# Masked attention over 200 items for 512 users: values stored in another order, cut in other pieces, and the context turned by one transpose

## The diff under test

Value tiles are stored as eighths, halves, whole blocks (before: whole blocks, eighths, halves). The first tile of each block is weighed in the order of before (whole blocks, then the rest), the second with eighths and halves first. The last tile's pieces are now 18 blocks (1,152 KB), 20 (1,280 KB), 8 (512 KB) and 4 (256 KB) of 128 columns; before they were 16, 16, 10 and 8. The two picking matmuls become one transpose of the whole 128 x 128 context; VectorE multiplies it by a parity mask where ScalarE made a plain copy, and W_value, stacked twice over 128 partitions, adds the two parities up in the projection. The mask is built by VectorE in four small fills; GpSimd's three instructions for `pick` are gone.

```diff
-    CUTS = (N_FULL * VB // 2, N_FULL * VB, (N_FULL + EIGHTHS_T + N_HALF // 2) * VB, VCOLS)
+    HALF_AT = EIGHTHS_T * VB
+    FULL_AT = HALF_AT + N_HALF * VB
+    CUTS = (0, 5, 7, PAIRS_T)
...
-                        for c, end in enumerate(CUTS):
+                        for c, cut in enumerate(CUTS):
+                            end = FULL_AT + cut * GRP * VB
...
-            def turn_context(n):
-                act.wait_ge(s_context_t, n + 1)
-                nc.scalar.copy(context_t[:], ps_context_t).then_inc(s_context_t_copied, 1)
...
+            for e in range(2):
+                nc.vector.memset(own_parity[e * D:(e + 1) * D, :, e], 1.0).then_inc(s_parity, 1)
+                nc.vector.memset(own_parity[e * D:(e + 1) * D, :, 1 - e], 0.0).then_inc(s_parity, 1)
...
+            def keep_own(n):
+                if n == 0:
+                    dve.wait_ge(s_parity, 4)
+                else:
+                    dve.wait_ge(s_project, n)
+                dve.wait_ge(s_context_t, n + 1)
+                nc.vector.tensor_tensor(context_t[:], ps_context_t, own_parity[:].rearrange("p i e -> p (i e)"),
+                                        ALU.mult).then_inc(s_context_t_copied, 1)
...
             for n in range(NBLK):
+                if n > 0:
+                    keep_own(n - 1)
                 shift(n)
...
             def weigh(n, s):
                 in_pieces = n == NBLK - 1 and s == NT - 1
...
+                    for k in range(PAIRS_T):
+                        weigh_full(s, k)
                     pe.wait_ge(s_sta_rest, 3 * (n + 1))
...
+                    last = weigh_rest(s)
+                else:
+                    if in_pieces:
+                        pe.wait_ge(s_value_piece[0], 16)
+                    weigh_rest(s)
+                    for k in range(PAIRS_T):
+                        if in_pieces and k in CUTS:
+                            pe.wait_ge(s_value_piece[CUTS.index(k) + 1], 16)
+                        last = weigh_full(s, k)
                 last.then_inc(s_value_used, 1)
...
-                nc.tensor.matmul(ps_context_t, context[:, 0, :], pick[:, 0, :], start=True, stop=False)
-                nc.tensor.matmul(ps_context_t, context[:, 1, :], pick[:, 1, :], start=False, stop=True) \
-                    .then_inc(s_context_t, 1)
+                nc.tensor.transpose(ps_context_t, context[:], ident[:]).then_inc(s_context_t, 1)
...
-                nc.tensor.matmul(ps_project, context_t[:], w_value_t[:], start=True, stop=True).then_inc(s_project, 1)
+                nc.tensor.matmul(ps_project, context_t[:], w_value_twice[:], start=True, stop=True).then_inc(s_project, 1)
...
-        "values": np.concatenate([full, eighth, half], axis=2),
+        "values": np.concatenate([eighth, half, full], axis=2),
```

More of the change, by code:

```diff
@@ L64, in masked_attention_kernel @@
         targets_sb = sb("targets_sb", [D, B])
-        w_value_t = sb("w_value_t", [D, D])
+        w_value_twice = sb("w_value_twice", [P, D])
         w_both = sb("w_both", [D, 2 * D])
@@ L71, in masked_attention_kernel @@
         own_pair = sb("own_pair", [P, PAIRS, 2])
-        pick = sb("pick", [P, 2, P])
+        own_parity = sb("own_parity", [P, PAIRS * GRP, 2])
         sta_query = sb("sta_query", [P, GRP, PAIRS, PITCH])
@@ L85, in masked_attention_kernel @@
         inv_sum = sb("inv_sum", [P, NBLK])
-        context = sb("context", [P, 2, D])
-        context_t = sb("context_t", [D, P])
+        context = sb("context", [P, 2 * D])
+        context_t = sb("context_t", [P, P])
         result = sb("result", [P, NBLK, D])
@@ L99, in masked_attention_kernel @@
         ps_w_both = ps_small[0:D, 256:256 + 2 * D]
-        ps_context_t = ps_small[0:D, 0:P]
+        ps_context_t = ps_small[:, 0:P]
         ps_project = ps_small[:, P:P + D]
@@ L113, in masked_attention_kernel @@
         s_ident = sem("s_ident")
-        s_pick = sem("s_pick")
+        s_parity = sem("s_parity")
         s_own = sem("s_own")
@@ L181, in _ @@
             nc.gpsimd.memset(sta_half[:], 0.0).then_inc(s_half_zero, 1)
[L183 to L188, removed]
             for n in range(NBLK):
@@ L201, in _ @@
             act.dma_start(mask_sb[:], mask_rows).then_inc(s_mask, 16)
-            act.dma_start(w_value_t[:], w_value_cols).then_inc(s_w_value, 16)
+            act.dma_start(w_value_twice[:], w_value_cols).then_inc(s_w_value, 16)
             act.wait_ge(s_both, 1)
@@ L247, in _ @@
                 if n > 0:
-                    turn_context(n - 1)
                     finish(n - 1)
@@ L253, in _ @@
                     place_odd_queries(n + 1)
-            turn_context(NBLK - 1)
             finish(NBLK - 1)
@@ L311, in take_context @@
                     dve.wait_ge(s_context_t, n)
-                nc.vector.tensor_copy(context[:], ps_context[:, 0:VB].rearrange("p (e d) -> p e d", e=2)) \
-                    .then_inc(s_context, 1)
+                nc.vector.tensor_copy(context[:], ps_context[:, 0:VB]).then_inc(s_context, 1)
+            def keep_own(n):
[6 more added lines that the diff above has]
+                                        ALU.mult).then_inc(s_context_t_copied, 1)
             place_even_queries(0)
@@ L325, in _ @@
                 take_context(n)
+            keep_own(NBLK - 1)
         @block.tensor
@@ L368, in turn_weights, with weigh_full, weigh_rest @@
                     .then_inc(s_turn_rest, 1)
+            def weigh_full(s, k):
+                for g in range(GRP):
+                    c = FULL_AT + (k * GRP + g) * VB
+                    last = nc.tensor.matmul(
+                        ps_context[g * GU:(g + 1) * GU, 0:VB], window(sta_full, PITCH, g, s * PAIRS_T + k),
+                        value_ring[:, s, c:c + VB], start=s == 0 and k == 0,
+                        stop=s == NT - 1 and k == PAIRS_T - 1)
+                return last
+            def weigh_rest(s):
+                for k in range(EIGHTHS_T):
+                    g = s * EIGHTHS_T + k
+                    nc.tensor.matmul(ps_context[g * GU:(g + 1) * GU, 0:VB],
+                                     sta_eighth[:, g].rearrange("p i e -> p (i e)"),
+                                     value_ring[:, s, k * VB:(k + 1) * VB], start=False, stop=False)
+                for k in range(HALVES_T):
+                    for g in range(GRP):
+                        c = HALF_AT + (k * GRP + g) * VB
+                        last = nc.tensor.matmul(
+                            ps_context[g * GU:(g + 1) * GU, 0:VB], window(sta_half, PITCH_H, g, s * HALVES_T + k),
+                            value_ring[:, s, c:c + VB], start=False, stop=False)
+                return last
             def weigh(n, s):
                 in_pieces = n == NBLK - 1 and s == NT - 1
-                if in_pieces:
-                    pe.wait_ge(s_value_piece[0], 16)
-                else:
+                if not in_pieces:
                     pe.wait_ge(s_value[s], 16 * (n + 1))
@@ L379, in weigh @@
                         pe.wait_ge(s_context, n)
[L380 to L387, removed]
@@ L388, in weigh @@
-                if s == 0:
-                    pe.wait_ge(s_sta_rest, 3 * (n + 1))
[L390 to L405, removed]
+                    for k in range(PAIRS_T):
+                        weigh_full(s, k)
@@ L406, in weigh, with turn_context @@
+                    pe.wait_ge(s_sta_rest, 3 * (n + 1))
+                    last = weigh_rest(s)
[7 more added lines that the diff above has]
+                        last = weigh_full(s, k)
                 last.then_inc(s_value_used, 1)
-            def pick_context(n):
-                if n == 0:
-                    pe.wait_ge(s_pick, 2)
+            def turn_context(n):
@@ L430, in _ @@
                     if n > 0 and s == 0:
-                        pick_context(n - 1)
+                        turn_context(n - 1)
                     if n > 0 and s == NT - 1:
@@ L436, in _ @@
                     weigh(n, s)
-            pick_context(NBLK - 1)
+            turn_context(NBLK - 1)
             project(NBLK - 1)
@@ L465 @@
         "targets": target.T,
-        "w_value_cols": np.asarray(inputs["L0_rec_W_value"]).T,
+        "w_value_cols": np.concatenate([np.asarray(inputs["L0_rec_W_value"]).T] * 2, axis=0),
         "mask_rows": mask.reshape(NBLK, P, L).transpose(1, 0, 2),
         "keys": k,
-        "values": np.concatenate([full, eighth, half], axis=2),
+        "values": np.concatenate([eighth, half, full], axis=2),
     }
```

## The computation

```python
q = target_key @ W_target.T                                   # (512, 64)
k = einsum('bld,ed->ble', item_keys, W_item)                  # (512, 200, 64)
v = einsum('bld,ed->ble', item_values, W_value)
scores = einsum('bd,bld->bl', q, k) / sqrt(64)
scores = scores + -1e8 * (1 - mask)
w = softmax(scores, axis=1)
out = einsum('bl,bld->bd', w, v)                              # (512, 64)
```

## Baseline

| | before |
|---|---|
| median of 3 runs | 137.28 us |
| the profiled execution's own time | 138.12 us |
| its span in the trace | 135.6 us |
| mean granted TensorE clock | 0.835 |
| PE / PEld busy | 57% / 41% of the span |
| DVE / ACT / POOL busy | 8% / 6% / 5% |
| mean DMA rate | 393 GB/s over the span |
| share of DMA in the chain that ended last | 69% (PE 25%) |

### One profiled run, no edit

How to read it: one execution, slowest core, us unless ns; L and a number is a source line. 1 busy time by engine, 2 the same in 40 slices (tenths; PEclk the granted TensorE clock), 3 DMA queues, 4 the chain that set the end, 5 groups by cost and what they waited for, 6 DMA issues and landing times.

```text
span 135.6 us, 2901 instructions
## 1 busy us (share of the span) xinstructions
PE 76.9 (57%) x1354; PEld 54.9 (41%) x1354; DVE 11.4 (8%) x38; ACT 8.3 (6%) x26; POOL 6.3 (5%) x18
## 2 busy tenths in 40 slices
PE   0002299739180493959262492959371494947982
PEld 0000165419180252629161361629271252616971
DVE  5000000330000000022000000022000000022000
ACT  0300000030000000040000000040000000030001
POOL 7700000010000000010000000010000000010000
PEclk9999999986998568686999869595999559595599
DMA  5999999999999999999999999999999999999700
GB/s 136 458 383 384 393 422 417 440 385 476 398 446 415 438 428 408 468 408 438 405 455 420 423 450 393 453 423 426 426 432 435 423 438 423 428 385 412 308 20 10
DMA packets 3707, 53.32 MB, mean 393 GB/s; under 512 B 1009, under 2 KB 1073, under 8 KB 1521
## 3 DMA queue, kind: packets, MB, share of 16 engines
q1 hardware_dynamic: 2736, 52.43, 91.6%
q10 hardware_dynamic: 960, 0.72, 1.6%
HBM read 53.02 MB, written 0.13 MB: 392 GB/s over the span
## 4 chain that ended last, share of the span: by engine, by line
DMA 69%; PE 25%; ACT 1%; issue 1%; ACTq 1%; DVE 0%; POOL 0%; DVEq 0%
DMA key_ring<-keys 39%; DMA value_ring<-values 20%; PE ps_scores L351 13%; DMA targets_sb<-targets 10%; PE ps_context L385 6%; PE ps_context L403 3%; PE ps_query L428 1%; PE ps_small L422 1%; PE ps_query L335 1%; PE ps_context L395 0%; ACT result L240 0%; ACT expd L223 0%; ACTq L199 0%; PE ps_turn_rest L365 0%; PE ps_small L412 0%
## 5 line engine op out<-in xcount | busy, mean ns | idle before, releaser
L351 PE MATMUL ps_scores<-key_ring,sta_query 128*32 128x200 f32 x512 | 36.8, 466 | 21.2 <-DMA key_ring<-keys 20.7
L351 PEld LDWEIGHTS ps_scores<-key_ring,sta_query 128*32 128x32 f32 x512 | 22.1, 152 | 34.7 <-DMA key_ring<-keys 22.2
L385 PE MATMUL ps_context<-value_ring,sta_full 128*32 128x128 f32 x512 | 21.4, 335 | 12.7 <-DMA value_ring<-values 12.6
L385 PEld LDWEIGHTS ps_context<-value_ring,sta_full 128*32 128x32 f32 x512 | 18.2, 138 | 15.7 <-DMA value_ring<-values 14.9
L403 PE MATMUL ps_context<-value_ring,sta_half 128*32 128x128 f32 x256 | 11.0, 291 | 0.0
L403 PEld LDWEIGHTS ps_context<-value_ring,sta_half 128*32 128x32 f32 x256 | 8.8, 116 | 0.4 <-DMA value_ring<-values 0.2
L330 PE MATMUL ps_small<-w_query_sb 64*64 64x128 f32 x2 | 0.7, 444 | 10.6 <-DMA w_query_sb<-w_query 10.6
L194 POOL COPY half_twice<-expd 128x128 f32<-128x128 f32 x4 | 1.4, 348 | 113.9 <-ACT expd L223 113.9
L278 DVE TENSOR_TENSOR biased<-ps_scores,mask_bias 128x200 f32<-128x200 f32 x4 | 1.5, 366 | 51.5 <-PE ps_scores L351 51.5
L235 ACT COPY context_t<-ps_small 64x128 f32<-64x128 f32 x4 | 1.0, 258 | 75.5 <-PE ps_small L413 75.5
L361 PE MATMUL ps_turn_full<-ident,expd 128*128 128x128 f32 x4 | 1.3, 322 | 6.1 <-ACT expd L223 6.1
(11 more groups left out here) (37 smaller groups left out, 30.2 us busy)
## 6 DMA issues: line engine op xcount, KB each, us to landing
key_ring<-keys SPq DMA_DIRECT2D x8, 3200.0 KB, 25.6
value_ring<-values SPq DMA_DIRECT2D x7, 3200.0 KB, 27.3
value_ring<-values SPq DMA_DIRECT2D x2, 1024.0 KB, 24.2
value_ring<-values SPq DMA_DIRECT2D x1, 640.0 KB, 26.3
value_ring<-values SPq DMA_DIRECT2D x1, 512.0 KB, 27.0
mask_sb<-mask_rows ACTq DMA_DIRECT2D x1, 400.0 KB, 22.1
targets_sb<-targets ACTq DMA_DIRECT2D x1, 128.0 KB, 14.2
out<-result ACTq DMA_DIRECT2D x4, 32.0 KB, 9.8
```

The source lines that it names most:

```text
L351: last = nc.tensor.matmul(ps_scores[g * GU:(g + 1) * GU, 0:L], window(sta_query, PITCH, g, s * PAIRS_T + k), key_ring[:, s, c:c + KB], sta ...
L385: nc.tensor.matmul(ps_context[g * GU:(g + 1) * GU, 0:VB], window(sta_full, PITCH, g, s * PAIRS_T + k), value_ring[:, s, c:c + VB], start=s ...
```

## Forecast, written ahead of the run

DMA was taken to set the pace up to 128.6 us, TensorE to be nearly the limit at the end; 0.10 + 0.26 - 0.03 = 0.33 us off 137.28 gave 136.95, say 136.9 us, range 136.3 to 137.7.

## Timing with the edit

New time over old: 0.9938, so faster.

| | before | after |
|---|---|---|
| median of 15 runs each | 137.63 us | 136.87 us |
| lowest to highest | 137.07 to 138.66 | 136.37 to 137.37 |
| ratio to before | | 0.9938, 95% interval 0.9917 to 0.9959 |
| the profiled execution's own time | 138.12 us | 137.14 us |
| its span in the trace | 135.6 us | 135.3 us |

Faster by 0.76 us by the medians, 0.85 us by the ratio (0.0062 x 137.66, the mean of before). The spans of the two profiled executions differ by 0.24 us (time less what lies outside), their times by 0.98 us. So the pair of traces holds less than half of the gain, and the rest has to be looked for outside the span: before the first or behind the last record.

A forecast was written before the change was run, and what follows sets the result against it.

The forecast's parts named there:

- a sum of -0.33 us: Closing chain: 0.10 for the last piece + 0.26 for the transpose - 0.03 for the multiply, taken from 137.28 us.
- The closing chain: After the value sum: transpose for two picking matmuls saves 0.26 us, multiply for copy costs 0.03; projection and scaling unchanged.
- The last piece: End of the last value tile: four matmuls instead of eight save 0.19 us if it arrives late; 0.1 us taken.
- The cap: Last tile: with TensorE already behind, the smaller last piece can save no more than the 0.17 us gap.
- the start and the first three blocks: Up to the last block: these stay as they are, since DMA sets the pace and turned contexts have slack.
- the DMA queue set the pace: Span up to 128.6 us: DMA moves 405 GB/s at a share of 0.99, unaltered by the change.
- The clock as the strongest way to a slower end: Last tile at half clock: 50 matmuls cost 4.8 us instead of 2.4, about 139.3 us; slower by over 1%: 0.05.

The follow-up runs named there:

- the turn changed alone: Against before: only the context's turn changed (transpose, parity mask, stacked weights), order and pieces of the value tiles as before; median 137.07 us, ratio 0.9965.
- the tiles alone: Against before: only the new order and pieces of the value tiles, the two picking matmuls and the copy kept; median 137.24 us, ratio 0.9974.

## Review

### Why the prediction was right on the time and short on the gain

The time, 136.9 us, was met (136.87), and so were the direction and the range (136.3 to 137.7; faster, by less than 1%). But the forecast was a sum of -0.33 us, and the gain is 0.76 us by the medians and 0.85 by the ratio (0.56 to 1.14). The figure was met by luck: 0.33 was taken from a median of three runs, 137.28, where 15 runs gave 137.63 for the same kernel. From 137.63 the same sum gives 137.30 us, 0.43 us above what was measured.

The gain has no single cause; it is the sum of four parts. Two shorten the end of the span by 0.21 us each, and two, which the forecast didn't have, take about 0.3 us off the time outside the span. That it summed the traced chain alone is the largest miss of the prediction.

- **The closing chain, 0.21 us.** The forecast was 0.26 us off for one transpose in place of two picking matmuls and 0.03 on for the multiply, 0.23 us in all. Measured: 1.88 to 1.67 us between the context's copy and the final scaling, and 0.19 us in the mean span with the turn changed alone. The transpose took 0.34 us in the chain, the two matmuls 0.66; the multiply took 0.30, the copy 0.27, and it started 0.10 us behind the transpose, where the copy had started 0.02 us behind the second matmul. This step was right in mechanism and nearly in size.
- **The last piece, 0.21 us where it is waited for.** The forecast was 0.1 us: four matmuls less behind the landing would save 0.19 us if the piece came late, but TensorE was taken to be behind already, so that no more than the gap of 0.17 us that the trace showed before the piece could be saved. This term was mis-sized. From the last landing to the end of the sum 0.69 us pass with eight matmuls and 0.48 us with four, and in most executions of both kernels that landing is waited for: it was in seven of the nine traces of kernels with all their matmuls, and with twelve matmuls of the tile ahead left out of the kernel of before the time stayed at 137.63 us against 137.67. The gap of 0.17 us belongs to one execution, in which TensorE had the half clock (0.50 to 0.54 granted) from 124.5 to 128.6 us. In another one with the same pieces it had the full clock and waited 1.05 us for the last piece. The cap did hold in the traced execution of after, where TensorE had no gap before the last piece and was some 0.19 us behind it (an estimate from the last packet of values, at 130.32 us); its sum ended just 0.03 us earlier than in before. With a last piece of eight blocks again, and all else as after the change, the ratio was 0.9965 in place of 0.9938, and the new order of the tiles as such brought nothing that shows.
- **ScalarE's program, 0.21 us outside the span.** Not in the forecast. Moving the context's copy to VectorE leaves 58 instructions on ScalarE in place of 62. With four one-column copies added where ScalarE idles, and all else as after the change, the time outside the span was 1.97 us (1.90 to 2.06); without them it is 1.76 (1.68 to 1.85). After the change with GpSimd's fills of the picking matrix put back it was 1.72 us, and the kernel of before with the larger load of W_value had 2.01 us against 2.04 without: neither is the cause.
- **VectorE's program, 0.10 us on average outside the span.** Not in the forecast either. With 65 instructions on VectorE, 16 of 75 executions of before took 2.29 to 2.61 us outside the span; of 22 executions with 77 on VectorE and ScalarE's program at the old length none took more than 2.07. A load of 8 KB of instructions stood 2.3 us behind the end of the span in two traces with the old turn, both of executions of that long kind (2.55 and 2.36 us outside). Two more traces with 65 instructions have no such load on record and 1.95 and 1.97 us outside. In the traces of every kernel with 77 it stands at 123 to 124 us, where it costs nothing that shows: with twelve fills added to VectorE's program the ratio to before was 1.0005. By the Trainium skill's page "Runtime: NRT & Kernel Launch", section "Instruction fetch mechanics", the sequencer fetches its instructions by a DMA queue of its own, in blocks of 16 KiB, and the cost of crossing from one to the next is mostly hidden. The traces show ten such 16 KB loads in each kernel and also 8 KB ones; of the latter the one inside the span is hidden, and the one behind its end stands in its two traces beside 0.4 and 0.6 us more than the usual 1.97 us outside it.

Together 0.21 + 0.21 + 0.21 + 0.10 = 0.73 us; measured are 0.85 us (0.56 to 1.14). About 0.3 of it lie outside the span, where neither the chain nor the windows can show them. By the mean spans the tiles alone brought 0.35 us, uncertain by 0.10; the 0.14 us more than in the traces may be chance, or a last piece that lands earlier, and neither is shown.

The forecast that the start and the first three blocks stay as they are held: DMA is at 9 tenths there in both pages, and the last packet of values ended at 130.32 us in both traces. But it let the DMA queue set the pace at 405 GB/s up to 128.6 us; that rate is of 124.5 to 126.6 us, and from 126.6 to 128.6 us the queue moved 266 GB/s at a share of 0.65. The clock as the strongest way to a slower end didn't come: in both traces it was back at full from 128.6 us on (1.00 and 0.98 granted to 130.4), and no run of after was above 137.37 us.

What stays open: why four instructions on ScalarE are worth 0.21 us outside the span (0.05 us for each, or a boundary that its program crosses); only 58 and 62 were tried. It isn't shown by itself that the late load is VectorE's; it moved when VectorE's program alone was lengthened. And the 0.1 us between the four parts and the measured gain is less than what the measurement is uncertain by.

### What to carry to other kernels

Compare the time less the span over all runs before reading a small difference from a trace: here 0.3 of 0.85 us lay outside, and it followed the length of ScalarE's and VectorE's programs. For a last piece, count the work that follows its landing (0.69 us for eight matmuls, 0.48 for four), and don't cap the gain by the wait that one execution shows, since TensorE's clock ahead of it differs from one execution to the next. A figure that is met from a baseline of three runs says little on the size of the gain; compare the difference.

### What the runs showed of the hardware

- The time outside the span has narrow values that belong to the program: 1.68 to 1.89 us in all 51 executions of the five kernels with 58 instructions on ScalarE, and never below 1.90 us in those with 62. (Spans are kept to 0.1 us; the means, 1.72 to 1.76 and 1.97 to 2.12 us, are well apart.)
- The same stretch of the same matmuls runs at either clock: at 124.5 to 126.6 us TensorE was granted 0.50 in the traces of before and after, 0.68 with the tiles alone and 1.00 with the turn alone, with DMA at 399 to 410 GB/s in all four. The spans of these four executions lie between 135.2 and 135.6 us, and the one at the full clock throughout that stretch is just 0.13 us shorter than that of after.
- Where the last piece is waited for, what follows it took the same time in each trace of that form: 4.79 to 4.81 us to the end of the span in three traces with the old turn and eight matmuls, 4.35 to 4.36 us in three with the new turn and four.
